# A flamingo layer with routed experts: the router's small loads put ahead of the expert weights, the token table split between two engines, and TensorE's register loads spread over the blocks

### What is the reference?

```python
def _clamped_swiglu(x, wg, wu, wd):
    g = jnp.clip(x @ wg.T, -ALPHA, ALPHA)
    u = jnp.clip(x @ wu.T, -ALPHA, ALPHA)
    return jax.nn.silu(g) * u @ wd.T
flat = hidden.reshape(-1, Dd)
logits = flat @ router_w.T
scores = jnp.sqrt(jax.nn.softplus(logits))
_, idx = jax.lax.top_k(scores + expert_bias, K)     # K = 4
topv = jnp.take_along_axis(scores, idx, axis=1)
topv = topv / (topv.sum(axis=-1, keepdims=True) + 1e-20)
probs = jnp.zeros((T, E), flat.dtype).at[jnp.arange(T)[:, None], idx].set(topv)
def body(acc, xs):
    wg, wu, wd, p = xs
    return (acc + p[:, None] * _clamped_swiglu(flat, wg, wu, wd), None)
out, _ = jax.lax.scan(body, jnp.zeros_like(flat), (gate_w, up_w, down_w, probs.T))
out = out + _clamped_swiglu(flat, shared_gate_w, shared_up_w, shared_down_w)
...
x = x + jnp.tanh(g_ffn[1]) * out
```

### What does the change do?

The four small loads (identity, router weights, bias, and the plan of constants) move from the start of `mix_experts` into `ExpertWeights.load`, ahead of the expert weights, and share one semaphore. `whose` is compared on VectorE, one instruction for each of the four picks, each followed by the one that makes `here`; GpSimd multiplies by the token's number, also once for each pick. `expert_at` is computed before them. TensorE loads 20 registers before the row matmuls, and in the block loop one at the end of each step, 16 blocks ahead of the step's block.

```diff
-    def __init__(self, sc, weights_in):
-        self.weights_in = weights_in
+    def __init__(self, sc, weights_in, router_wT, expert_bias, ident_in, plan_in):
+        self.weights_in, self.small_in = weights_in, (router_wT, expert_bias, ident_in, plan_in)
+        self.ident = sc.sb("ident", [128, 128])
+        self.plan = sc.sb("plan", [128, sum(PLAN.values())])
+        self.router = sc.sb("router", [128, CH, E])
+        self.bias = sc.sb("bias", [TT, E])
+        self.small_loaded = sc.sem("small_ld")
...
     def load(self, sp):
+        router_wT, expert_bias, ident_in, plan_in = self.small_in
+        sp.dma_start(self.ident[:, :], ident_in).then_inc(self.small_loaded, 16)
+        sp.dma_start(self.router[:, :, :], router_wT.rearrange("(c p) e -> p c e", p=128)).then_inc(self.small_loaded, 16)
+        sp.dma_start(self.bias[:, :], expert_bias.partition_broadcast(TT)).then_inc(self.small_loaded, 16)
+        sp.dma_start(self.plan[:, :], plan_in).then_inc(self.small_loaded, 16)
         sp.dma_start(self.shared[:, :], self.weights_in[0]).then_inc(self.shared_loaded, 16)
...
-def mix_experts(nc, router_wT, expert_bias, ident_in, plan_in, xs, gate, xn_d, y_d, ew, out):
-    NX, NY, LAG = 8, 4, 4
+def mix_experts(nc, xs, gate, xn_d, y_d, ew, out):
+    NX, NY, LAG, AHEAD = 8, 4, 4, 20
...
-        ident = sc.sb("ident", [128, 128])
-        plan = sc.sb("plan", [128, sum(PLAN.values())])
-        wr = sc.sb("wr", [128, CH, E])
-        eb = sc.sb("eb", [TT, E])
+        ident, plan, wr, eb = ew.ident, ew.plan, ew.router, ew.bias
...
         @block.sync
...
-            sp.dma_start(ident[:, :], ident_in).then_inc(loaded, 16)
-            sp.dma_start(wr[:, :, :], router_wT.rearrange("(c p) e -> p c e", p=128)).then_inc(loaded, 16)
-            sp.dma_start(eb[:, :], expert_bias.partition_broadcast(TT)).then_inc(b_loaded, 16)
-            sp.dma_start(plan[:, :], plan_in).then_inc(plan_loaded, 16)
...
         @block.gpsimd
...
-            pool.wait_ge(plan_loaded, 16)
+            pool.wait_ge(ew.small_loaded, 64)
...
             for t in range(NTILE):
...
-            pool.wait_ge(picked, 1)
-            tokens = plan[0:TT, plan_columns("token")]
+            tokens = plan[0:TT, plan_columns("token")].rearrange("p (n a) -> p n a", a=1).broadcast_to([TT, NTILE, NBLK])
             for k in range(TOPK):
-                for t in range(NTILE):
-                    pool.tensor_scalar(whose[:, k, t, :], plan[0:TT, plan_columns("block")], picks[2][:, t, k:k + 1],
-                                       tokens[:, t:t + 1], ALU.is_equal, ALU.mult).then_inc(whose_made, 1)
+                pool.wait_ge(here_made, 2 * k + 1)
+                pool.tensor_tensor(whose[:, k], whose[:, k], tokens, ALU.mult).then_inc(whose_made, 1)
...
         @block.tensor
...
-            pe.wait_ge(loaded, 32)
+            pe.wait_ge(ew.small_loaded, 64)
...
             for t in range(NTILE):
...
+            def first_column(b):
+                return pe.value_load(expert_at[0:1, b:b + 1], min_val=0, max_val=(E - 1) * WCOLS)
...
             pe.wait_ge(ended, 1)
...
+            pe.wait_ge(ended, 2)
+            firsts = [first_column(b) for b in range(AHEAD)]
             for k in range(TOPK):
-                pe.wait_ge(here_made, k + 1)
-                pe.wait_ge(whose_made, NTILE * (k + 1))
+                pe.wait_ge(here_made, 2 * k + 2)
+                pe.wait_ge(whose_made, k + 1)
                 for t in range(NTILE):
...
-            pe.wait_ge(ended, 2)
...
-            firsts = []
             for s in range(NBLK + LAG):
-                if s < NBLK and s % 8 == 0:
-                    firsts += [pe.value_load(expert_at[0:1, b:b + 1], min_val=0, max_val=(E - 1) * WCOLS)
-                               for b in range(s, min(NBLK, s + 8))]
...
                 if s >= 4:
                     down(s - 4, firsts[s - 4])
+                if AHEAD <= s + AHEAD - LAG < NBLK:
+                    firsts.append(first_column(s + AHEAD - LAG))
...
             dve.wait_ge(picked, 1)
-            for k in range(TOPK):
-                dve.tensor_tensor(here[:, k], plan[0:TT, plan_columns("place")].rearrange("p (a s) -> p a s", a=1)
-                                  .broadcast_to([TT, NTILE, SLOT]), picks[0][:, :, k:k + 1].broadcast_to([TT, NTILE, SLOT]),
-                                  ALU.is_equal).then_inc(here_made, 1)
             dve.wait_ge(at_made, 1)
             dve.tensor_scalar(expert_at[:, :], small_ps[0:1, 64:64 + NBLK], float(E - 1), float(WCOLS), ALU.min, ALU.mult
                               ).then_inc(ended, 1)
+            blocks = plan[0:TT, plan_columns("block")].rearrange("p (a b) -> p a b", a=1).broadcast_to([TT, NTILE, NBLK])
+            places = plan[0:TT, plan_columns("place")].rearrange("p (a s) -> p a s", a=1).broadcast_to([TT, NTILE, SLOT])
+            for k in range(TOPK):
+                dve.tensor_tensor(whose[:, k], blocks, picks[2][:, :, k:k + 1].broadcast_to([TT, NTILE, NBLK]), ALU.is_equal
+                                  ).then_inc(here_made, 1)
+                dve.tensor_tensor(here[:, k], places, picks[0][:, :, k:k + 1].broadcast_to([TT, NTILE, SLOT]), ALU.is_equal
+                                  ).then_inc(here_made, 1)
             dve.wait_ge(rows_made, 1)
...
```

More of the change, by code:

```diff
@@ L1767, in mix_experts @@
         logits_ps, place_ps, small_ps, row_ps = h_ps[1], t_ps[0], t_ps[1], t_ps[0]
-        loaded, plan_loaded, b_loaded, x_stored = sc.sem("ld"), sc.sem("plan_ld"), sc.sem("b_ld"), sc.sem("x_stored")
+        x_stored = sc.sem("x_stored")
         dve_steps, xn_ready, turned, turn_kept = sc.sem("dve_steps"), sc.sem("xn_ready"), sc.sem("turned"), sc.sem("turn_kept")
@@ L2040, in _ @@
             ch.link(dve.scalar_tensor_tensor(flat(score), flat(z), 1.0 / RSQRT, flat(p), ALU.mult, ALU.mult))
-            dve.wait_ge(b_loaded, 16)
+            dve.wait_ge(ew.small_loaded, 64)
             ch.link(dve.tensor_tensor(flat(choice), flat(score),
@@ L2169, in build @@
         with nc.sbuf_tensor("x34", [TT, NTILE, D], F32) as xs, ExitStack() as ctx:
-            ew = ExpertWeights(Scope(nc, ctx, "ew"), a["expert_w"])
+            ew = ExpertWeights(Scope(nc, ctx, "ew"), a["expert_w"], a["router_wT"], a["expert_bias"], a["ident"], a["plan"])
             close_heads(nc, a["wo1"], a["bv"], a["bo"], x2_d, qT, xs, gate, ew)
-            mix_experts(nc, a["router_wT"], a["expert_bias"], a["ident"], a["plan"], xs, gate, xn_d, y_d, ew, out)
+            mix_experts(nc, xs, gate, xn_d, y_d, ew, out)
 def kernel(**inputs):
```

### Where does the old version spend its time?

One profiled execution on the slowest core, in us unless ns is written; L12 is line 12 of the kernel. 1 busy time (PEld: TensorE's weight loads), 2 busy tenths in 40 slices (PEclk: granted clock), 3 DMA queues, 4 the chain that ended last, 5 costly groups with the idle time before them and its releaser, 6 DMA issues. The chain is left out here.

```text
span 1968.5 us, 35276 instructions
## 1 busy us (share of the span) xinstructions
PE 1639.1 (83%) x12254; PEld 1321.0 (67%) x12254; DVE 1235.8 (63%) x3484; ACT 976.0 (50%) x1718; POOL 905.6 (46%) x813
## 2 busy tenths in 40 slices
PE   6899999999999988783479999999999986457780
PEld 5688888888888878772236666676677665346660
DVE  3387888888888844636136767677767774454333
ACT  3455555555555532411137777777777763113340
POOL 2374565456644400001357656775677530165326
PEclk9999999999999998896569999999999998667885
DMA  4623332332233134001001000010001002603333
GB/s 152 194 61 104 79 72 63 98 82 73 63 93 87 28 106 173 1 16 41 16 16 33 17 17 17 17 33 17 17 17 33 2 2 59 260 3 109 110 91 98
DMA packets 90054, 126.54 MB, mean 64 GB/s; under 512 B 11203, under 2 KB 71267, under 8 KB 89414
## 3 DMA queue, kind: packets, MB, share of 16 engines
q1 hardware_dynamic: 80038, 105.18, 18.0%
q0 software_dynamic: 4368, 11.41, 2.4%
q10 hardware_dynamic: 5520, 8.26, 1.2%
HBM read 99.60 MB, written 25.22 MB: 63 GB/s over the span
## 5 line engine op out<-in xcount | busy, mean ns | idle before, releaser
L533 ACT CAST a_pT_hi<-a_t 125x512 fp32r<-125x512 f32 x336 | 175.3, 595 | 276.8 <-PE a_t L482 276.8
L1557 DVE TENSOR_SCALAR_CACHE_REDUCE a_probs<-a_s 112x500 f32<-112x500 f32 (+1 forms) x384 | 246.1, 664 | 38.2 <-PE a_s L1389 37.8
L1412 PEld LDWEIGHTS a_t<-a_ident,a_probs 112*125 112x125 f32 x1536 | 204.7, 188 | 80.4 <-issue 52.3
L581 DVE CUSTOM_DVE_ANT_0 a_probs<-a_s,cx_mask_add 128x500 f32<-128x500 f32 x336 | 216.6, 673 | 50.0 <-issue 49.9
L1412 PE MATMUL a_t<-a_ident,a_probs 112*125 112x112 f32 x1536 | 240.3, 283 | 8.0 <-ACT a_pT L1489 5.6
L594 DVE TENSOR_TENSOR a_pT_lo<-a_t,a_pT_hi 125x512 fp32r<-125x512 f32 x336 | 210.8, 682 | 11.1 <-ACT a_pT_hi L533 10.8
L1585 DVE COPY a_pT<-a_t 125x448 f32<-125x448 f32 x192 | 119.6, 623 | 150.1 <-PE a_t L1412 149.9
L1497 ACT ACTIVATE a_probs<-a_probs,a_row_min 112x1484 f32<-112x1484 f32 x128 | 197.4, 1542 | 16.7 <-DVE a_row_min L1580 16.7
L555 ACT ACTIVATE a_probs<-a_probs,a_row_min 128x1500 f32<-128x1500 f32 x112 | 175.6, 1568 | 18.7 <-DVE a_row_min L586 18.7
L482 PEld LDWEIGHTS a_t<-a_ident,a_probs 128*125 128x125 f32 x1344 | 163.4, 187 | 12.0 <-ACT a_probs L555 3.8
L42 POOL TENSOR_TENSOR cx_cT_hi<-cx_rawT,cx_ones 128x1500 fp32r<-128x1500 f32 x16 | 43.0, 2689 | 277.5 <-DMA cx_raw<-in_ctx 277.5
(11 more groups left out here) (368 smaller groups left out, 3851.5 us busy)
## 6 DMA issues: line engine op xcount, KB each, us to landing
ew_routed<-in_expert_w SPq DMA_DIRECT2D x4, 3072.0 KB, 25.1
cx_rawT<-in_ctxT SPq DMA_DIRECT2D x16, 750.0 KB
cx_raw<-in_ctx SPq DMA_DIRECT2D x16, 750.0 KB
a_rawT<-in_ctxT SPq DMA_DIRECT2D x16, 750.0 KB, 4.2
y_d<-mx_y SPq DMA_DIRECT2D x59, 128.0 KB, 1.7
cx_q_raw<-q_d SPq DMA_DIRECT2D x16, 448.0 KB, 14.3
c_raw<-o_d SPq DMA_DIRECT2D x4, 1792.0 KB, 9.0
qT<-inv_d SPq DMA_DIRECT2D x16, 256.0 KB, 4.3
```

The lines of the kernel that those rows point to most:

```text
L533: act.copy(pT_hi[unit][:, 4 * f:4 * f + 4, r * RT:(r + 1) * RT], t_ps[f][0:KT, :].rearrange("p (k t) -> p k t", t=RT)).then_inc(turn_hi, 1)
L581: ins = dve.tensor_tensor_reduce(probs[s % 2][:, keys], s_ps[c][:, 0:CK], cx.mask_add[p][:, keys], -SCALE, BIG, ALU.add, ALU.min, part_min ...
L1412: mm = pe.transpose(bank[0:KT, r * TT:(r + 1) * TT], probs[u % 2][:, r, TILE[j] * KT:(TILE[j] + 1) * KT], ident[0:TT, 0:TT])
L1557: dve.tensor_scalar(probs[p][:, r, first + lo:first + CK], s_ps[0:TT, r, lo:CK], -SCALE, BIG, ALU.mult, ALU.min, accum_out=part_min[:, p, ...
```

### How long did it take before?

| what | us |
|---|---|
| median of 3 runs | 1967.46 |
| the profiled execution's own time | 1970.67 |
| its span | 1968.5 |
| last stage (`mix_experts`) begins | 1684.63 |
| first transposes of the router | 1703.80 |
| places of all picks known on VectorE | 1741.53 |
| first gather issued on GpSimd | 1768.35 |
| first block's transposes | 1774.12 |
| last block's down product ends | 1918.72 |
| granted clock of TensorE, 1790.8 to 1811.0 (one group of 8 blocks) | 0.84 |
| DMA share, 1684 to 1704 | 0.99 |

### Did it help?

The kernel now needs 2.8% less time.

The changed kernel takes 1914.63 us (median of 4 runs, 1912.41 to 1918.06) against 1968.32 us for the kernel before in the same comparison: 53.7 us less, a ratio of 0.9724 with a 95% interval of 0.9699 to 0.9749.

The account below looks back on a forecast made before the run. The prediction took the last stage's end to be set by the weights' load ahead of the router, the token table, and TensorE with its register loads; 10.5, 4.5 and 29 us gained, sum 44, gave 1923.5 us, range 1908 to 1943.

Parts of the forecast that it names:

- The router starts when the tokens are ready, 10.5 us earlier.: Head of the last stage: the normalized tokens release TensorE's transposes near 1693.3 instead of 1703.80 us, 10.5 us gained.
- The cost that was foreseen: Start of the last stage: it begins an estimated 2 us later, once the queue has issued everything.
- The token table gains 4.5 us.: Token table ahead of the gathers: the row matmuls end at 1762 to 1767 instead of 1767.2 us, 4.5 us gained.
- the bound that the prediction named: Token table: all 64 row matmuls take 14.6 us at the pace of the earlier group of 16.
- the case it leaned to: Token table: the 64 row matmuls take perhaps 9.5 us if the clock rises.
- GpSimd multiplies by the token's number in about 1 us for each pick.: Token table: the last multiply takes 1 us, within some 8 us for VectorE and GpSimd together.
- Each single load leaves 0.4 us open, so that the loop falls by 29 us.: Block loop: a load costs about 0.55 us, 0.4 counted; the loop falls from 144.6 to about 115.5 us.
- The lower clock behind each stop.: Block loop: the first two blocks behind each eight loads run slower, gate and up products 1.71 us instead of 0.87.
- The way to the other side: Block loop: a load per block keeps TensorE at the lower clock, about 1988 us; slower by over 0.2% had chance 0.04.
- the loop's term: Block loop: 29 us gained by spreading 39 loads over 39 blocks.
- the table's: Token table: 4.5 us gained ahead of the gathers.

### Why was the prediction right in its range and wrong in its terms?

The time, 1914.63 us, lies in the stated range of 1908 to 1943, 9 us under the 1923.5 foretold. The main cause of the outcome is the block loop. TensorE no longer stops every eight blocks to load eight registers: with the loads spread singly and nothing else changed, the kernel took 1926.43 instead of 1968.66 us, 42.2 of the 53.7 us. The early small loads gave most of the rest: with them put back behind the weights, the changed kernel took 1927.75 us, 13.1 us more (9.7 us in the traces, cut at the same events). The new token table gave nothing; in the traces it cost 2.0 us, and the kernel with the spread loads and the new table but not the early small loads (1927.75 us) is no faster than the one with the spread loads alone (1926.43 us).

- *The router starts when the tokens are ready, 10.5 us earlier.* Right. TensorE's transposes were released by the layer norm, 11.4 us earlier counted from the stage before. The cost that was foreseen, a later start of the last stage for four more loads in front, was about 0.9 us in the two traces (18.22 us before and 19.10 us after, from the sum of the biases to the layer norm), not 2.

- *The token table gains 4.5 us.* This step failed. From the places of all picks to the issue of the first gather it took 26.82 us before and 28.82 after. That TensorE's 20 register loads would stand ahead of the row matmuls was foreseen, but two terms were too small. The loads took 13.5 us, from the table of the experts (`expert_at`) at 1726.93 to the first row matmul at 1740.48, 0.68 us each, where 11 us were counted. Those 11 us came from the 4.39 us for which eight loads stop TensorE in the loop, and in that stop the part that matmuls in flight had covered is already gone. And the 64 row matmuls took 13.88 us at a granted clock of 0.50, the bound that the prediction named, where 9.5 was the case it leaned to. The work of VectorE and GpSimd took 10.7 us instead of 8. With 8 instead of 20 registers loaded ahead this stretch took 23.02 us, which shows that the 20 loads set its end; the kernel's time moved by only 3.7 us, to 1910.97 us.

- *GpSimd multiplies by the token's number in about 1 us for each pick.* Three of four did (0.97 us); the first took 6.98 us. It started at 1727.56, 0.7 us after VectorE had begun its eight compares, and ended at 1734.54, 0.83 us after the last of them had ended at 1733.71. The same is seen in all four profiled kernels with this table (6.98 us for the first), and in both with the old one the first of GpSimd's 32 compares, beside VectorE's four, took 3.74 us where the median is under 0.6. The Trainium skill, page "SBUF — State Buffer", section "SBUF: two separate sides", says that VectorE and GpSimd share one pair of ports, which one of them holds for a whole instruction when the VectorE operation has two SBUF inputs and the GpSimd operation reads SBUF. The trace fits that: VectorE's compares read two tensors in SBUF and follow one another without a gap, and GpSimd's multiply, which reads SBUF, ended only behind all eight. In the kernel before, though, the long first compare on GpSimd ended at 1745.38, 0.85 us ahead of the end of VectorE's last. No kernel here took the compares away, so the cause is argued from the traces and not shown by a run.

- *Each single load leaves 0.4 us open, so that the loop falls by 29 us.* This is the term that was mis-sized most: nothing was left open. The forecast took a load at 0.55 us, an eighth of the stop of 4.39 us, and from that only 0.15 us as hidden; but the stop is what is left when a lead has been used up once for all eight loads. A block takes 1.63 us with a load and without one, and the loop fell by 45.5 us in the traces (147.35 to 101.87). What the prediction had right was that a load is partly hidden under matmuls in flight; the traces put that cover at about 1.0 us (eight loads of 0.68 us, 5.4 us together, stopped the matmuls for 4.39), and a load takes 0.68. With two loads in each block, 1.35 us, the cover no longer held: the loop took 123.97 us and the kernel 1937.0. The Trainium skill, page "DMA: Bandwidth & Descriptors", section "Latency and other measured facts", gives about 600 ns as the floor of a tensor load. The 0.68 us that a register load from `expert_at` takes here agree with it.

- *The lower clock behind each stop.* Right, and a large share: of the 45.5 us, 26.6 are the seven stops themselves and 18.2 the two blocks at the lower clock behind each of the six long ones. With single loads the granted clock over the loop was 0.98 instead of 0.84. The way to the other side, in which a load in each block keeps TensorE at the lower clock, didn't come: even with two loads in each block, and a stop of 0.3 us in each, the granted clock was 0.98.

In the sum, the loop's term was 16.5 us too small and the table's 6.5 us too large, and they partly cancelled. That the time lies well inside the range is in part luck: with the 6.5 us of the table gained as forecast, it would have been about 1908 us (an estimate), at the range's edge.

### What carries over to other kernels?

A stop that an instruction stream makes for register loads is read best per group: the first load or so is free as long as its time is under the lead that the stream has over the matmuls, here 0.68 under about 1.0 us, and everything beyond stops the matmuls. What follows the stop is paid as well: with two loads in each block 0.35 us beyond the lead cost 0.55 us a block, and behind the stops of 4.2 to 4.4 us the next two blocks ran at the lower clock, which they didn't behind stops of 0.3 and 0.97 us. So nearly the same loads cost 45 us of the loop in groups of eight and nothing that the trace shows when spread. And where work is moved ahead of a wait, sum up what else then stands on that engine before the wait's end: 20 loads in front of the row matmuls took what the faster table had given.

### What did the runs show of the hardware that was not expected?

- TensorE's clock didn't rise during 13.88 us of unbroken row matmuls (64 with 59 columns: granted clock 0.50, its lower level of 1.2 GHz), ahead of which the engine had idled for 15.59 us, while over the block loop it stood at 0.98, even with two loads and a stop of 0.3 us in each block.
- The same 32 logits' matmuls took 3.54 to 3.81 us in three executions and 6.18 us in three others, with the early small loads and without them.
- One GpSimd multiply of 472 columns took 6.98 us beside VectorE's compares and 0.97 us once they had ended.
